# Expert tiles: gates and row numbers go straight into four buffers, and additions wait for all earlier ones only at an expert's first tile

## The chip, the cores and the metric

The kernel runs on one core of a Trainium2 chip. The metric is the time of one execution on the device, in microseconds (us), as the median of several runs. The engines are PE (TensorE; its weight loads are shown as PEld), DVE (VectorE), ACT (ScalarE), POOL (GpSimd) and SP (SyncE, which here only issues DMAs).

## The reference

A vision tower with one layer. 32 images of 384 x 384 are cut into 576 patches each and embedded into 256 numbers per token (18,432 tokens). Then follow an attention-like block with a decay over earlier tokens and a mixture of experts:

```python
h = _L0_tok_ref(x, W, b)
h = h + _L0_attn_ref(_layernorm(h), ...)
h = h + _L0_ffn_ref(_layernorm(h), ...)

# _L0_ffn_ref: E = 6 experts, each token goes to TOP_K = 2 of them
top_w, top_i = jax.lax.top_k(expert_logits, TOP_K)
routing_weights = jax.nn.softmax(top_w, axis=-1)
h1 = jax.nn.relu(jnp.einsum('bsd,edh->bseh', features, expert_w1) + expert_b1)
h2 = jax.nn.relu(jnp.einsum('bseh,ehf->bsef', h1, expert_w2) + expert_b2)
expert_out = jnp.einsum('bsef,efo->bseo', h2, expert_w3) + expert_b3
combined = jnp.sum(sel * routing_weights[..., None], axis=2)
```

## The kernel before

The work has two stages. **Stage A** goes over pairs of images: embedding, attention, layer norms, the router, and at its end each token's row (its normalised numbers as high and low halves, its six gates and its own number) is scattered to the lists of its two experts in DRAM. The sum of embedding and attention is written to the output.

**Stage B**, the expert stage, is the one that the change touches. The lists are read in tiles of 512 rows (BT). There are 77 tiles (btiles): enough for any split of the 36,864 rows over six experts, so the last ones may be dummies, whose rows point past the output. A tile belongs to one expert. DVE works out a table in SBUF with two numbers per tile, the offset in the lists and the expert; engines read them with value_load (`entry`, line 529). Each engine has its own program over the tiles, tied by semaphores; tiles are numbered (i, j), j being 0 or 1, and most buffers and semaphores exist once for each j. The order on each engine is written out by hand, and `tile_loop` (line 495) runs the first double tile, then a hardware loop with three double tiles to a turn (line 499), then the rest:

- SP loads the tile's rows, 528 KB (line 548), once the transposes and the gate copies of the tile two before are done.
- PE: first matrix (`hidden(0)`, line 593, into banks b_tr and b_rt), transposes of the next tile (line 569, b_tok), third matrix of the tile before (`output`, line 608, b_proj), second matrix (`hidden(1)`, line 593, b_w and b_s). At a double tile's start it loads three expert numbers.
- ACT: the two ReLUs (line 649), the high half of the transposed rows (line 640), and the tile before scaled by its gates into og_b (`weighted`, line 658, four pieces of 128 rows).
- DVE: `split(0)` (lines 750 and 752: a cast to f16 and the subtraction of it, twice), `gates` (728 and 730), `copy_low` (714), `out_bias` of the tile before (761), `biases` of the next (721), `keep_gates` (737 and 739), `split(1)`. At a double tile's start it loads three expert numbers.
- POOL: four indirect DMAs for each tile (line 805), each adding 128 rows of 1 KB to the output in DRAM at the rows' own numbers.

`gates` copies the tile's four gates and four row numbers a row out of the loaded rows into small buffers gs_in[j] and num_in[j]; `keep_gates` copies these into gs_b[j] and num_b[j], which ACT and POOL read, and for that it waits until the additions of the same j one double tile before have landed (adds_out[j], 16 for each DMA and so 64 for each tile). POOL waits before each tile's four DMAs until the additions of the tile before have landed, since a token's second expert adds to the same row:

```python
wait(pool, num_ready[j], i)
wait(pool, adds_out[b], a)      # (a, b) is the tile before (i, j)
```

Of the kernel before, what the change touches and what calls it, by code (L numbers as in the profile page):

```python
# [34 lines left out]
D = 256  # L35
E = 6
# [169 lines left out]
def build(nc, x, tok_w, tok_b, decay, mix, wk, wv, wr, wo, rw1, rb1, rw2, rb2, ew1, eb1, ew2, eb2, ew3, eb3,  # L206
# [10 lines left out]
    with ctx:  # L217
# [93 lines left out]
        texp = sb("texp", [1, btiles])  # L311
        table = sb("table", [1, 2, btiles], I32)
        rbase = sb("rbase", [P, E])
# [148 lines left out]
        og_b = [kv_flat[:, i * 4 * D:(i + 1) * 4 * D].rearrange("p (j w) -> p j w", j=4) for i in range(2)]  # L462
        gs_in = [carve(4) for _ in range(2)]
        num_in = [carve(4) for _ in range(2)]
        num_b = [carve(4) for _ in range(2)]
        gs_b = [carve(4) for _ in range(2)]
        bt_bank = b_tok
# [7 lines left out]
        bias_ready = [sig(f"bias_ready{j}", 1) for j in range(2)]  # L475
        gs_got = [sig(f"gs_got{j}", 1) for j in range(2)]
        num_got = [sig(f"num_got{j}", 1) for j in range(2)]
        num_ready = [sig(f"num_ready{j}", 1) for j in range(2)]
# [16 lines left out]
        def tile_loop(eng, body):  # L495

            body(0)
            rounds = (half_tiles - 2) // 3
            with eng.Fori(0, rounds) as i:
                for u in range(3):  # L500
                    body(i * 3 + u + 1)
            for i in range(3 * rounds + 1, half_tiles):
                body(i)

# [27 lines left out]
        def stage_b_sync(sp):  # L532

            sp.wait_ge(table_ready, 2)
            sp.wait_ge(dump_out, 32)
            for e in range(E):
                at = sp.value_load(tails[0:1, e:e + 1], min_val=0, max_val=dummy)
                sp.dma_start(lists[bass.ds(at, BT)], lists[dummy:dummy + BT]).then_inc(tails_out, 16)
            sp.wait_ge(tails_out, 16 * E)
            wait(sp, scat, pairs - 1)  # L540

            def body(i):
                for j in tiles_of(i):
                    at = entry(sp, 0, i, j)

                    wait(sp, bt_done[j], i - 1)
                    wait(sp, num_got[j], i - 1)
                    sp.dma_start(rows_b[j], lists[bass.ds(at, BT)].rearrange("(j p) w -> p j w", p=P)).then_inc(
                        rows_in[j].sem, 16)

            tile_loop(sp, body)
            for j in range(2):
                wait(sp, adds_out[j], last_of(j))

        def stage_b_tensor(pe):
# [54 lines left out]

            def body(i):
                expert = [entry(pe, 1, i, j) for j in tiles_of(i)]
                last = entry(pe, 1, i - 1, 1) if exists(i - 1) else None
                for j in tiles_of(i):
                    a, b = before_tile(i, j)
                    hidden(0, i, j, expert[j])
                    if tile_after(i, j):
                        transposes(*tile_after(i, j))
                    if exists(a):
                        output(a, b, expert[0] if j else last)  # L620
                    hidden(1, i, j, expert[j])

# [3 lines left out]
            wait(pe, h2_ready, pairs - 1)  # L626
            pe.wait_ge(table_ready, 2)
            pe.wait_ge(packs_in, 16 * E)
# [4 lines left out]
        def stage_b_scalar(act):  # L633
            f_ = nc.scalar.activation

            def copy_high(i, j):
                wait(act, bt_done[j], i)
                a, b = before_tile(i, j)
                wait(act, hid_done[0][b], a)
                f_(yt_b[:, 0], bt_bank[0][:].bitcast(F16).rearrange("p (c s) -> p c s", c=2),  # L640
                   ACT.Copy).then_inc(yth_ready[j].sem, 1)

            def relu(m, i, j):
                a, b = before_tile(i, j)
# [7 lines left out]
            def weighted(i, j):  # L652

                wait(act, gs_ready[j], i)
                wait(act, adds_out[j], i - 1)
                for t in range(4):
                    wait(act, o_ready[j], i, t // 2)
                    f_(og_b[j][:, t, :], o_b[:, t, :], ACT.Copy, scale=gs_b[j][:, t:t + 1]).then_inc(
                        og_ready[j].sem, 1)

            def body(i):
                for j in tiles_of(i):
                    a, b = before_tile(i, j)
                    relu(0, i, j)
                    if tile_after(i, j):
                        copy_high(*tile_after(i, j))
                    relu(1, i, j)
                    if exists(a):
                        weighted(a, b)

            wait(act, wkv_done, pairs - 1)
            copy_high(0, 0)
            tile_loop(act, body)
            weighted(*last_tile)

        def stage_b_vector(dve):
# [87 lines left out]

            def body(i):
                expert = [entry(dve, 1, i, j) for j in tiles_of(i)]
                if tile_after(i, 1) and len(expert) == 2:
                    expert.append(entry(dve, 1, i + 1, 0))
                for j in tiles_of(i):
                    a, b = before_tile(i, j)  # L770
                    split(0, i, j)
                    gates(i, j, expert[j])
                    if tile_after(i, j):
                        copy_low(*tile_after(i, j))
                    if exists(a):
                        out_bias(a, b)
                    if tile_after(i, j):
                        biases(*tile_after(i, j), expert[j + 1])
                    keep_gates(i, j)
                    split(1, i, j)  # L780

            wait(dve, sum_done, pairs - 1)
            dve.wait_ge(table_ready, 2)
            dve.sem_inc(dve_hold, 1)
# [7 lines left out]
        def stage_b_pool(pool):  # L792

            for s in h2_out:
                wait(pool, s, pairs - 1)
            pool.wait_ge(dump_out, 32)

            def body(i):
                for j in tiles_of(i):
                    a, b = before_tile(i, j)  # L800
                    wait(pool, num_ready[j], i)
                    wait(pool, adds_out[b], a)
                    for t in range(4):
                        hold(pool, pool_hold, og_ready[j], i, t)
                        nc.gpsimd.indirect_dma_start(  # L805
                            out, bass.IndirectOffsetOnAxis(ap=num_b[j][:, t:t + 1].bitcast(U32), axis=0),
                            og_b[j][:, t, :], None, compute_op=ALU.add).then_inc(adds_out[j].sem, 16)
# [465 lines left out]
        def _(dve):  # L1273
# [264 lines left out]
            v.tensor_copy(idf[:], idi[:])  # L1538
            link(v.tensor_copy(tk[:], tki[:]))
            link(v.tensor_tensor(before[:], before[:], id16[:], ALU.subtract))  # L1540
            for e in range(E):
# [92 lines left out]
        def _(pool):  # L1634
# [68 lines left out]
            def body(p):  # L1703
                for name, n, q in steps(p, pairs):
                    if base_name(name) in do:
# [11 lines left out]
                             channel_multiplier=-1)  # L1717
            g_.iota(tki[:], pattern=[[1, btiles]], base=0, channel_multiplier=0)
            g_.iota(idi[:], pattern=[[P, TILES]], base=0, channel_multiplier=1).then_inc(setup_p, 1)
            pool.wait_ge(amax_ready, 1)  # L1720
# [50 lines left out]
```

## Time and profile before

| | |
|---|---|
| runs, median (lowest to highest) | 2612.79 us (2608.45 to 2618.06, 3 runs) |
| the profiled execution: its time, its span | 2614.93 us, 2613.2 us |
| busy share of the span | PE 84%, DVE 65%, POOL 56%, ACT 45% |
| granted PE clock, mean of the span | 0.942 of full speed |
| adds of stage B (line 805) | 308; the first starts at 1714.8 us, the last at 2606.0 us |
| DMA queue of POOL | 79.34 MB, 17.1% of 16 engines |

Spans on POOL are the profiler's view of its DMA instructions. The profile names for each idle time the event that ended it; where an engine waited for two things the name can be that of the other one. "Issue" is time in which an engine waited for nothing that the profile shows. The chain of waits that ended last is traced back for only 13 us, so stage B has to be read from waits and timelines.

### The profile page before, as it was taken

The numbers are of one execution on the slowest core, as the hardware profiler recorded it, in microseconds if no ns is written. First come the engines' busy times: TensorE is split into PE (matmuls) and PEld (weight loads), VectorE is DVE, ScalarE is ACT, GpSimd is POOL, SyncE is SP. The second block draws the span as 40 slices with busy tenths as digits, with TensorE's granted clock in tenths as the row PEclk, the third lists the DMA queues.
The fourth block names the chain that finished last, engine by engine and source line by source line (L and its number), as shares of the span: only waits on it lengthen the run. The fifth ranks groups of instructions, "written<-read, shape, count | busy, mean of one in ns | idle before, by whom it ended". The sixth has DMA issues, their size and how long they took to land. (4 is left out here: it accounts for less than half of the span.)

```text
span 2613.2 us, 49637 instructions
## 1 busy us (share of the span) xinstructions
PE 2184.1 (84%) x13792; PEld 1679.4 (64%) x13793; DVE 1695.6 (65%) x4257; ACT 1163.8 (45%) x2367; POOL 1461.3 (56%) x1410
## 2 busy tenths in 40 slices
PE   1699999999998999999998986288887787877875
PEld 1588788788887888878877864155444444444443
DVE  5177687778776777768777775265656556565553
ACT  3235444534543544543453452154444444444443
POOL 0225765675575576576566564345556555565555
PEclk9799999999998999999998997599999999999998
DMA  8934553363363363354345131345455554555544
GB/s 260 187 63 90 138 132 103 92 157 95 74 163 91 72 163 100 87 140 126 99 102 131 57 116 50 110 84 97 84 95 89 92 96 85 94 90 90 97 84 64
DMA packets 207343, 276.88 MB, mean 106 GB/s; under 512 B 17857, under 2 KB 195778, under 8 KB 207042
## 3 DMA queue, kind: packets, MB, share of 16 engines
q1 hardware_dynamic: 149058, 196.49, 29.7%
q0 software_dynamic: 58176, 79.34, 17.1%
q14 instruction: 89, 0.73, 0.1%
q8 instruction: 20, 0.33, 0.1%
HBM read 170.61 MB, written 108.39 MB: 107 GB/s over the span
## 5 line engine op out<-in xcount | busy, mean ns | idle before, releaser
L805 POOL DMA_INDIRECT out_rows<-kv,arena x308 | 520.9, 1691 | 402.3 <-DMA out_rows<-kv,arena 180.4
L960 PE MATMUL b_tok<-embed_w,arena 96*128 96x256 f32 (+1 forms) x2304 | 580.9, 411 | 60.2 <-DMA arena<-in_x 52.9
L960 PEld LDWEIGHTS b_tok<-embed_w,arena 96*128 96x128 f32 (+1 forms) x2304 | 539.9, 308 | 77.5 <-issue 53.5
L1696 POOL DMA_INDIRECT expert_lists<-row,posu x288 | 295.9, 1028 | 150.5 <-issue 96.2
L608 PE MATMUL b_proj<-arena,k 128*128 x1848 | 242.3, 293 | 122.8 <-DVE k L750 119.6
L608 PEld LDWEIGHTS b_proj<-arena,k 128*128 128x128 f16 x1848 | 186.8, 104 | 169.0 <-issue 135.9
L649 ACT ACTIVATE arena<-b_w,arena,un 128x512 f32<-128x512 f32 x77 | 59.9, 777 | 425.6 <-PE b_w L593 335.0
L1380 DVE RECIPROCAL gate<-gate 128x288 f32<-128x288 f32 x128 | 246.5, 1936 | 0.5
L1056 PE MATMUL b_w<-dec,kv 128*128 128x288 f32 (+9 forms) x1024 | 240.8, 369 | 2.1 <-DVE gate L1386 2.1
L1662 POOL TENSOR_TENSOR rwl<-gate,rwh 128x288 f16<-128x288 f32 x128 | 97.7, 768 | 222.2 <-ACT rwh L1212 221.9
L752 DVE TENSOR_TENSOR k<-arena,k 128x512 f16<-128x512 f32 x308 | 213.3, 693 | 10.5
L1056 PEld LDWEIGHTS b_w<-dec,kv 128*128 128x128 f32 (+1 forms) x1024 | 174.0, 190 | 69.4 <-issue 44.2
L1302 DVE SCALAR_TENSOR_TENSOR xf<-diff,mixs,y1t 128x384 f32<-128x384 f32 x288 | 203.3, 755 | 18.5 <-POOL diff L1643 15.2
L1656 POOL TENSOR_TENSOR xl<-xf,xh 128x768 f16<-128x768 f32 x96 | 160.7, 1680 | 50.8 <-ACT xh L1191 50.1
L750 DVE CAST k<-arena 128x512 f16<-128x512 f32 x308 | 131.3, 426 | 78.1 <-issue 68.7
L737 DVE COPY arena<-arena 128x4 f32<-128x4 f32 x77 | 13.1, 170 | 258.7 <-DMA out_rows<-kv,arena 258.7
L1144 ACT ACTIVATE y<-h,nm,rs 128x256 f32 (+1 forms) x144 | 80.6, 592 | 181.9 <-POOL nm L1673 175.1
L977 PE MATMUL b_proj<-wh,xh 128*128 128x256 f16 x576 | 158.1, 275 | 1.1
L977 PE MATMUL b_proj<-wh,xl 128*128 128x256 f16 x576 | 158.0, 274 | 0.0
L977 PE MATMUL b_proj<-wl,xh 128*128 128x256 f16 x576 | 157.9, 274 | 0.0
L1191 ACT ACTIVATE xh<-xf 128x768 f16<-128x768 f32 x144 | 120.5, 837 | 70.5 <-DVE xf L1302 57.4
L593 PE MATMUL b_w<-k,arena 128*128 128x512 f16 x462 | 114.1, 383 | 42.0 <-DVE k L750 40.2
(241 smaller groups left out, 4519.7 us busy)
## 6 DMA issues: line engine op xcount, KB each, us to landing
arena<-in_x SPq DMA_DIRECT2D x96, 576.0 KB, 7.9
arena<-in_x SPq DMA_DIRECT2D x96, 564.0 KB, 14.1
arena<-expert_lists SPq DMA_DIRECT2D x77, 528.0 KB, 4.7
out_rows<-h SPq DMA_DIRECT2D x144, 128.0 KB, 7.7
arena<-expert_packages SPq DMA_DIRECT2D x6, 898.0 KB, 9.1
out_rows<-kv,arena POOLq DMA_INDIRECT x308, 4.1
arena<-in_ew SPq DMA_DIRECT2D x18, 256.0 KB, 5.8
expert_lists<-row,posu POOLq DMA_INDIRECT x288, 5.0
```

What stands on the lines that cost most here:

```text
L608: last = mm(dst, l, r, start=(n == 0), stop=(n == 5))
L750: v.tensor_copy(hid_b[m][:, 0, f, :], hid[m][:, f, :]).then_inc(hidh_ready[m][j].sem, 1)
L752: v.tensor_tensor(hid_b[m][:, 1, f, :], hid[m][:, f, :], hid_b[m][:, 0, f, :], ALU.subtract).then_inc(hidl_ready[m][j].sem, 1)
L805: nc.gpsimd.indirect_dma_start(out, bass.IndirectOffsetOnAxis(ap=num_b[j][:, t:t + 1].bitcast(U32), axis=0), og_b[j][:, t, :], None, compu ...
L960: last = mm(bank_[:, 0:D], arena[0:rows, a:a + (P - 1) * PATCH + 1:PATCH], embed_w[0:rows, j, :], start=(j == 0), stop=(j == QS - 1))
L977: last = mm(dst, l, r, start=(i == 0), stop=(i == len(parts) - 1))
L1056: last = mm(b_w[:, lo:HALF], kv[p0:p0 + size, t, fs], dec[p0:p0 + size, s0:s0 + HALF - lo], start=(i == 0), stop=(i == top))
L1191: f(xh[:, i, :, group_slot(n)], xf[:, m % 2], ACT.Copy).then_inc(xh_ready.sem, 1)
L1302: last = v.scalar_tensor_tensor(out_of(g, xf[:, n % 2, c, :]), out_of(g, diff[:, c, :]), mixs[:, i, c:c + 1], at(g, c, 0), ALU.mult, ALU.add)
L1380: v.reciprocal(dst, dst).then_inc(inv_ready.sem, 1)
L1656: g_.tensor_tensor(xl[:, i, :, group_slot(n)], xf[:, (3 * n + i) % 2], xh[:, i, :, group_slot(n)], ALU.subtract).then_inc(xl_pool.sem, 1)
L1696: g_.indirect_dma_start(lists, bass.IndirectOffsetOnAxis(ap=posu[:, i, n:n + 1], axis=0), row[:, n, :], None).then_inc(scat.sem, 16)
```

## The change

- `gates` writes gates and row numbers straight into gs_b and num_b, which now have four buffers each (slot 2 x half + j, half being the double tile's parity). It waits for the additions of the same j two double tiles before. `keep_gates` and the buffers gs_in and num_in are gone, and SP waits for num_ready.
- The table has a third number for each tile: a count that adds_out of the tile before must have reached. For tile n it is 64 times (n-1)//2, which that semaphore reaches when tile n-3 has landed; at an expert's first tile and at dummies it is 64 more, when tile n-1 has landed; it is at least 64. DVE makes it with three more linked operations and one more, and the waits for the table want 3 in place of 2. POOL loads these numbers at each double tile's start.
- `body` gets and hands on the expert in a register: PE and DVE load one expert number for each tile, in the middle of the tile, and two (PE) or one (DVE) at a turn's start.
- A turn of the loop holds four double tiles: nine turns in place of twelve.

```diff
         def tile_loop(eng, body):
 
-            body(0)
-            rounds = (half_tiles - 2) // 3
+            body(0, 0, None)
+            rounds = (half_tiles - 2) // 4
             with eng.Fori(0, rounds) as i:
-                for u in range(3):
-                    body(i * 3 + u + 1)
...
+                e = None
+                for u in range(4):
+                    e = body(i * 4 + u + 1, (u + 1) % 2, e)
...
-            def body(i):
-                expert = [entry(pe, 1, i, j) for j in tiles_of(i)]
-                last = entry(pe, 1, i - 1, 1) if exists(i - 1) else None
...
                 for j in tiles_of(i):
                     a, b = before_tile(i, j)
-                    hidden(0, i, j, expert[j])
...
+                    hidden(0, i, j, this)
+                    after = tile_after(i, j)
+                    coming = entry(pe, 1, *after) if after else None
+                    if after:
+                        transposes(*after)
...
+            link(v.tensor_tensor(fresh[:, 1:], texp[:, 1:], texp[:, 0:btiles - 1], ALU.subtract))
+            link(v.scalar_tensor_tensor(fresh[:, 1:], fresh[:, 1:], 1.0, tge[:, 1:], ALU.min, ALU.max))
+            link(v.scalar_tensor_tensor(fresh[:, 1:], fresh[:, 1:], 16.0 * 4, settled[:, 0:btiles - 1], ALU.mult,
+                                        ALU.add))
+            v.tensor_scalar(table[:, 2, 1:], fresh[:, 1:], 16.0 * 4, None, ALU.max).then_inc(table_ready, 1)
...
-            def gates(i, j, e):
+            def gates(i, j, half, e):
 
                 wait(dve, rows_in[j], i)
-                wait(dve, num_ready[j], i - 1)
-                v.tensor_copy(gs_in[j], rows_b[j][:, :, bass.ds(e + D, 1)].rearrange("p j o -> p (j o)")).then_inc(
-                    gs_got[j].sem, 1)
-                v.tensor_copy(num_in[j].bitcast(U32), rows_b[j][:, :, D + E].bitcast(U32)).then_inc(
-                    num_got[j].sem, 1)
-
-            def keep_gates(i, j):
-
-                wait(dve, gs_got[j], i)
-                wait(dve, adds_out[j], i - 1)
-                v.tensor_copy(gs_b[j], gs_in[j]).then_inc(gs_ready[j].sem, 1)
-                wait(dve, num_got[j], i)
-                v.tensor_copy(num_b[j].bitcast(U32), num_in[j].bitcast(U32)).then_inc(num_ready[j].sem, 1)
+                wait(dve, adds_out[j], i - 2)
+                n = slot(half, j)
+                v.tensor_copy(gs_b[n], rows_b[j][:, :, bass.ds(e + D, 1)].rearrange("p j o -> p (j o)")).then_inc(
+                    gs_ready[j].sem, 1)
+                v.tensor_copy(num_b[n].bitcast(U32), rows_b[j][:, :, D + E].bitcast(U32)).then_inc(
+                    num_ready[j].sem, 1)
...
+            def body(i, half, e):
+                needed = [None if isinstance(i, int) and 2 * i + j == 0 else settled_adds(i, j) for j in tiles_of(i)]
                 for j in tiles_of(i):
                     a, b = before_tile(i, j)
                     wait(pool, num_ready[j], i)
-                    wait(pool, adds_out[b], a)
+                    if needed[j] is not None:
+
+                        pool.wait_ge(adds_out[b].sem, needed[j])
+                        pool.sem_inc(pool_hold, 1)
```

How the instructions stand: DVE inside the loop, tile j = 0, before, from the gate copies to the second split's first cast (ISA and REGISTER_ALU are register work of the sequencer; arena holds the small buffers, k the f16 halves, b_tok and b_proj are banks):

```order
L728 ISA [waits num_ready0,rows_in0]
L728 COPY arena<-arena 128x4
L730 COPY arena<-arena 128x4
L714 COPY arena<-b_tok 128x1024 [waits hid0_done0,bt_done1]
...
L721 ISA [waits o_ready1,hid1_ready1]
L721 COPY arena<-arena 128x260
L156 REGISTER_ALU [waits gs_got0]
L737 COPY arena<-arena 128x4 [waits adds_out0]
L739 COPY arena<-arena 128x4 [waits num_got0]
L750 CAST k<-arena 128x512 [waits o_done1,hid1_ready0]
```

And the same place in the changed kernel:

```order
L746 ISA [waits adds_out0]
L746 COPY arena<-arena 128x4
L748 COPY arena<-arena 128x4
L731 COPY arena<-b_tok 128x1024 [waits hid0_done0,bt_done1]
...
L534 ISA
L534 TENSOR_LOAD table
L534 ISA x2
L738 ISA [waits o_ready1,hid1_ready1]
L738 COPY arena<-arena 128x260
L760 CAST k<-arena 128x512 [waits o_done1,hid1_ready0]
```

The two copies that waited for adds_out ahead of the second split are gone; a wait for adds_out, of an older tile, stands ahead of the first gate copy, and a table load stands ahead of the biases.

PE, before, at the start of a double tile (b_s is the second matrix of the tile before, b_tr the first matrix of this one):

```order
L593 MATMUL b_s<-k,arena 128x512 x2
L499 REGISTER_ALU
L499 COMPARE_AND_BRANCH
L529 TENSOR_LOAD table
L529 ISA x2
L529 TENSOR_LOAD table
L529 ISA x2
L529 TENSOR_LOAD table
L529 ISA x2
L593 ISA [waits hid0_ready1,ytl_ready0,yth_ready0]
L593 MATMUL b_tr<-arena 128x512
```

And the changed kernel's only load of a tile in the middle of a turn, between the first matrix and the next tile's transposes:

```order
L598 MATMUL b_rt<-arena 128x512 x2
L534 ISA
L534 TENSOR_LOAD table
L534 ISA x2
L156 ISA
L574 MATMUL b_tok<-id,arena 128x128 [waits ytl_ready1,yth_ready1,rows_in0]
```

Three loads for two tiles, in one place, have become one for each tile.

## Rows read from the trace of the kernel before

**Rows 1.** Windows: busy time of each engine from the first to the last tile's adds.

```profile
core 0: us, PE busy (x) PEld busy (x) DVE busy (x) ACT busy (x) POOL busy (x), PEclk, DMA share, GB/s
1714.75:2600.40 885.65, 705.94 (x4800) 431.62 (x4797) 510.18 (x1200) 412.41 (x679) 514.68 (x305) 0.96 0.52 90
```

**Rows 2.** Waits, 1714 to 2601 us: who <- for whom: total us, times, longest us.

```profile
DVE arena L737 <- DMA out_rows<-kv,arena: 258.7, 75, 4.9
POOL out_rows L805 <- DMA out_rows<-kv,arena: 180.4, 47, 5.0
...
PE b_proj L608 <- DVE k L750: 119.6, 67, 4.0
...
PEld b_tok L569 <- DMA arena<-expert_lists: 5.2, 13, 0.8
```

**Rows 3.** Timeline of POOL: first and last tile, and two in the middle.

```profile
start us, us, engine line op out<-in xcount [idle before <-releaser]
1714.75 1.62 POOL L805 DMA_INDIRECT out_rows<-kv,arena  x1 [30.40 <-ACT kv L658]
...
2239.54 1.99 POOL L805 DMA_INDIRECT out_rows<-kv,arena  x1 [4.21 <-ACT kv L658]
2241.83 1.77 POOL L805 DMA_INDIRECT out_rows<-kv,arena  x1 [0.30 <-issue]
...
2245.77 1.59 POOL L805 DMA_INDIRECT out_rows<-kv,arena  x1 [0.30 <-issue]
2250.30 1.87 POOL L805 DMA_INDIRECT out_rows<-kv,arena  x1 [2.95 <-DMA out_rows<-kv,arena]
...
2600.38 1.55 POOL L805 DMA_INDIRECT out_rows<-kv,arena  x1 [2.94 <-issue]
```

**Rows 4.** Timeline of DVE over one tile, from a wait for adds to the next.

```profile
2238.75 0.17 DVE L737 COPY arena<-arena 128x4 f32<-128x4 f32 x1 [3.05 <-DMA out_rows<-kv,arena]
...
2238.89 0.42 DVE L750 CAST k<-arena 128x512 f16<-128x512 f32 x1
...
2249.46 0.17 DVE L737 COPY arena<-arena 128x4 f32<-128x4 f32 x1 [3.53 <-DMA out_rows<-kv,arena]
...
2250.67 0.42 DVE L750 CAST k<-arena 128x512 f16<-128x512 f32 x1
2251.12 0.69 DVE L752 TENSOR_TENSOR k<-arena,k 128x512 f16<-128x512 f32 x1
```

**Rows 5.** Timeline of PE: a stretch without waits, and one with them.

```profile
1706.35 1.06 PE L569 MATMUL b_tok<-id,arena 128*128 128x128 f16 x16
1707.24 2.78 PE L608 MATMUL b_proj<-arena,k 128*128 x24
1709.86 1.46 PE L593 MATMUL b_w<-k,arena 128*128 128x512 f16 x6
...
2247.17 1.47 PE L593 MATMUL b_tr<-arena 128*128 128x512 f16 x6 [0.46 <-issue]
...
2249.77 1.06 PE L569 MATMUL b_tok<-id,arena 128*128 128x128 f16 x16
2252.03 2.81 PE L608 MATMUL b_proj<-arena,k 128*128 x24 [1.21 <-DVE k L750]
```

**Rows 6.** Groups of instructions in the expert stage, shapes apart: busy us, mean ns, idle before.

```profile
L805 POOL DMA_INDIRECT out_rows<-kv,arena x305 | 516.2, 1693 | 401.4 <-DMA out_rows<-kv,arena 180.4 <-ACT kv L658 122.4 <-issue 98.6
...
L752 DVE TENSOR_TENSOR k<-arena,k 128x512 f16<-128x512 f32 x301 | 208.5, 693 | 10.3
...
L750 DVE CAST k<-arena 128x512 f16<-128x512 f32 x300 | 127.8, 426 | 71.0 <-issue 68.7 <-ACT arena L649 2.3
```

**Rows 7.** The loads of an expert number from the table, line 529, by engine.

```profile
L529 DVEq TENSOR_LOAD <-table x116: 299/306/747, 1669.3 to 2579.8; - x116
...
L529 PEldq TENSOR_LOAD <-table x116: 296/312/691, 1691.6 to 2583.8; - x116
```

**Rows 8.** Row loads, line 548: time from issue to landing.

```profile
DMA to landing us min/median/max: 3.7/4.7/5.5
```

More of the change, by code:

```diff
@@ L311, in build @@
         texp = sb("texp", [1, btiles])
-        table = sb("table", [1, 2, btiles], I32)
+        settled = sb("settled", [1, btiles + 1])
+        fresh = sb("fresh", [1, btiles])
+        settled_i = sb("settled_i", [1, btiles + 1], I32)
+        table = sb("table", [1, 3, btiles], I32)
         rbase = sb("rbase", [P, E])
@@ L462, in build @@
         og_b = [kv_flat[:, i * 4 * D:(i + 1) * 4 * D].rearrange("p (j w) -> p j w", j=4) for i in range(2)]
[L463 to L466, printed above, removed]
+        num_b = [carve(4) for _ in range(4)]
+        gs_b = [carve(4) for _ in range(4)]
         bt_bank = b_tok
@@ L495, in tile_loop, with slot @@
         def tile_loop(eng, body):
-            body(0)
-            rounds = (half_tiles - 2) // 3
+            body(0, 0, None)
+            rounds = (half_tiles - 2) // 4
             with eng.Fori(0, rounds) as i:
-                for u in range(3):
-                    body(i * 3 + u + 1)
-            for i in range(3 * rounds + 1, half_tiles):
-                body(i)
+                e = None
+                for u in range(4):
+                    e = body(i * 4 + u + 1, (u + 1) % 2, e)
+            e = None
+            for i in range(4 * rounds + 1, half_tiles):
+                e = body(i, i % 2, e)
+        def slot(half, j):
+            return 2 * half + j
         def before_tile(i, j):
@@ L609, in output, with body @@
                     last.then_inc(o_done[j].sem, 1)
-            def body(i):
-                expert = [entry(pe, 1, i, j) for j in tiles_of(i)]
-                last = entry(pe, 1, i - 1, 1) if exists(i - 1) else None
+            def body(i, half, known):
+                if known is None:
+                    known = entry(pe, 1, i - 1, 1) if exists(i - 1) else None, entry(pe, 1, i, 0)
+                last, this = known
                 for j in tiles_of(i):
                     a, b = before_tile(i, j)
-                    hidden(0, i, j, expert[j])
-                    if tile_after(i, j):
-                        transposes(*tile_after(i, j))
+                    hidden(0, i, j, this)
[3 more added lines that the diff above has]
+                        transposes(*after)
                     if exists(a):
-                        output(a, b, expert[0] if j else last)
-                    hidden(1, i, j, expert[j])
+                        output(a, b, last)
+                    hidden(1, i, j, this)
+                    last, this = this, coming
+                return last, this
             wait(pe, pos_ready, pairs - 1)
@@ L650, in relu, with weighted @@
                        bias=bias_b[j][:, 2 * m + f:2 * m + f + 1]).then_inc(hid_ready[m][j].sem, 1)
-            def weighted(i, j):
+            def weighted(i, j, half):
                 wait(act, gs_ready[j], i)
@@ L668, in body @@
                     if exists(a):
-                        weighted(a, b)
+                        weighted(a, b, half if j else 1 - half)
             wait(act, wkv_done, pairs - 1)
@@ L673, in stage_b_scalar @@
             tile_loop(act, body)
-            weighted(*last_tile)
+            weighted(*last_tile, last_tile[0] % 2)
         def stage_b_vector(dve):
@@ L763, in out_bias, with body @@
                                            ALU.mult, ALU.add).then_inc(o_ready[j].sem, 1)
[L765 to L768, printed above, removed]
+            def body(i, half, e):
+                this = entry(dve, 1, i, 0) if e is None else e
                 for j in tiles_of(i):
@@ L771, in body @@
                     split(0, i, j)
-                    gates(i, j, expert[j])
-                    if tile_after(i, j):
-                        copy_low(*tile_after(i, j))
+                    gates(i, j, half, this)
+                    after = tile_after(i, j)
+                    if after:
+                        copy_low(*after)
                     if exists(a):
                         out_bias(a, b)
-                    if tile_after(i, j):
-                        biases(*tile_after(i, j), expert[j + 1])
-                    keep_gates(i, j)
+                    if after:
+                        this = entry(dve, 1, *after)
+                        biases(*after, this)
                     split(1, i, j)
+                return this
             wait(dve, sum_done, pairs - 1)
-            dve.wait_ge(table_ready, 2)
+            dve.wait_ge(table_ready, 3)
             dve.sem_inc(dve_hold, 1)
@@ L796, in stage_b_pool, with settled_adds, body @@
             pool.wait_ge(dump_out, 32)
-            def body(i):
+            pool.wait_ge(table_ready, 3)
+            def settled_adds(i, j):
+                n = 2 * i + j
+                at = table[0:1, 2, n:n + 1] if isinstance(i, int) else table[0:1, 2, bass.ds(n, 1)]
+                return pool.value_load(at, min_val=64, max_val=64 * btiles)
+            def body(i, half, e):
+                needed = [None if isinstance(i, int) and 2 * i + j == 0 else settled_adds(i, j) for j in tiles_of(i)]
                 for j in tiles_of(i):
```

17 lines of the change are left out of this document (9 added, 8 removed).

## The prediction

> **What bounds the kernel now.** I read the windows first. From the first tile's adds to the last tile's, stage B takes 885.65 us, and no engine is full: PE is busy 705.94 of it, POOL 514.68, DVE 510.18, ACT 412.41 [rows 1]. So it is a chain of waits that sets the pace, and the waits say which one: DVE at line 737 (`keep_gates`) waits 75 times for landed adds, 258.7 us, and POOL waits at line 805 for them [rows 2]. The timeline of POOL shows the chain whole. Between the first adds of the first tile (1714.75) and of the last (2600.38) lie 76 tiles, 885.63 us, so one tile takes **11.65 us** [rows 3]. In tile 2239.54 the four DMAs are issued by 2247.36 (2245.77 + 1.59); DVE is let go by their landing at 2249.46, and POOL's next tile starts at 2250.30 [rows 3, 4]. The mean instruction on POOL is 1.693 us [rows 6] and the idle time between two is 0.30, so four take 4 x 1.693 + 3 x 0.30 = 7.67 us. The other 11.65 - 7.67 = **3.98 us** of each tile are landing and restart. POOL's work and its wait fill the period to the last hundredth: the adds are a serial chain, for every tile.
>
> The label "ACT" at 2239.54 does not speak against it: DVE was released by adds at 2238.75, 0.79 us before [rows 3, 4], and at 2250.30 the distance is 0.84. PE is the follower. It waits for DVE's casts at line 608, 119.6 us in 67 times [rows 2], as at 2252.03, because `split(1)` stands behind `keep_gates` on DVE: copy at 2249.46, casts after it, then the matmuls [rows 4, 5].
>
> **What a tile costs once the chain is gone.** Each tile but those at an expert's start waits only for adds three tiles back. Three tiles are over 26 us at any period below; the adds need 11.65. That wait is free, and so is that of `gates`, four tiles back. ACT's wait in `weighted` for the adds of two tiles before remains. It asks that issue, landing and restart (11.65) fit into two periods (over 17); some 6 us are spare.
>
> PE. First matrix: from 2247.17 to the next transposes at 2249.77 is 2.60; the second matrix is as long. The transposes from 1706.35 to 1707.24 are 0.89, the third matrix from 1707.24 to 1709.86 is 2.62 [rows 5]. Sum 2.60 + 2.60 + 0.89 + 2.62 = **8.71 us** without a gap. The granted clock was 0.96 in this stage [rows 1], that is 2.4 GHz with some stretches at 1.2; at the same mean, 8.71 / 0.96 = 9.07. PE will stand less, which speaks for a little less.
>
> Loads of experts. Before, PE loads three numbers in one place, and 0.46 us of idle remains in front of 2247.17, with "issue" [rows 5]. One takes 0.312 [rows 7] plus register work. Since 3 x 0.312 = 0.94 is already more than 0.46, a good part is hidden by matmuls queued ahead. One load at a time then costs between 0 (it hides behind the first matrix, 2.60) and 0.46 on a tile; I take 0.1. On DVE one load, 0.306 [rows 7], in front of a copy that waits for `out_bias` anyway, costs nothing; behind it DVE is not full.
>
> DVE. It is busy 510.18 / 76 = 6.71 a tile; two tiny copies go (0.17 each by the first of them [rows 4]), so 6.4. It no longer stands in `keep_gates`. Two splits of 2 x (0.43 + 0.69) [rows 6] are 4.5 of it, and each is wanted by PE 3.5 us after the matmuls that it follows (0.89 + 2.62): a ReLU and two splits, near 2.5, fit. ACT: 412.41 / 76 = 5.4.
>
> POOL. Four issues at 1.693 + 0.30 are 7.97. Some are longer: 1.99 where 1.55 is the shortest. If all were, 4 x 2.29 = 9.16. Its two loads for a double tile (as DVE's, 0.306 each and register work) run ahead while DMAs are being built; if nothing hid them they would add about 0.7 a tile, 8.7 in all.
>
> One thing speaks against the change: on the same core, casts on DVE stretch the adds. The add at 2250.30 takes 1.87 with a cast at 2250.67 (0.42) and a subtraction at 2251.12 (0.69) inside it [rows 3, 4]: 0.32 over 1.55, less than the cast alone and nothing for the subtraction. So I price the contention at what four casts a tile already cost, with 9.16 as the bound. The Trainium skill, SBUF — State Buffer, section "SBUF: two separate sides", says that GpSimd and certain DVE operations (two-port modes, or two SBUF inputs against a GpSimd operation that reads SBUF) exclude each other for a whole instruction, and that building descriptors on GpSimd stalls with it; by it the sum would be the third rival's below, by the rows it is 7.97. The trace agrees that casts stretch the adds, by 0.32 here, and disagrees on the subtraction, which overlaps without effect.
>
> Rows. SP loads the rows of the tile after next once `gates` is done, and landing takes 4.7 us, 3.7 to 5.5 [rows 8]. After the first matrix come a ReLU and the split (about 2.2, and up to 1.2 more if `weighted`, near 1.7 on ACT, stands ahead of the ReLU), the issue (0.3) and the landing: 2.2 + 0.3 + 4.7 = 7.2 to 2.2 + 1.2 + 0.3 + 5.5 = 9.2. PE wants them one period after that matrix. Already now PE waits for them 13 times, 5.2 us [rows 2], with gates held late. DMA engines, 0.52 busy now [rows 1], would be at 0.52 x 11.65 / 9.2 = 0.66, so landings will be at the long end. The period is then the larger of PE's 9.07 + 0.1 and this: I take **9.2 us**.
>
> At a first tile of an expert (five) and at some two dummies POOL still pays 3.98. With 9.2 - 7.97 = 1.2 us spare a tile and the 6 us spare at ACT it catches up, so the five cost nothing; at the end, after which nothing catches up, and for the start, where a pipeline fills as before, I add 7 us. The table's four operations, 0.3 to 0.5 us each, stand before the row loads, which wait for the last scatters anyway: nothing. Fewer turns: nothing. Stage A: nothing changes.
>
> **Sum**: 76 x (11.65 - 9.2) = 186, less 7 is 179. Against the profiled execution, 2614.93 - 179 = 2436 us; its own time is 2 us above the median of the runs, so **2434 us**.
>
> **The rivals.**
> 1. *PE alone bounds*, without gaps and with a nearly full clock: 8.75 us. 76 x 2.9 = 220, less 7: 2400. For it: the stretches of PE without waits. Against: PE's waits for rows.
> 2. *A second bound above PE*: rows later than 5.5 us, because adds and row loads now always overlap, or POOL at 9.16 plus loads. 10.1 us: 76 x 1.55 = 118, less 7: 2502. For it: the 13 waits.
> 3. *Slower: the port between DVE and POOL.* If every cast and every subtraction stopped an add in full, a tile on POOL would be 4 x (1.55 + 0.30) + 4 x 0.43 + 4 x 0.69 = 11.88, and with fewer idle stretches of DVE nothing would fall between. That is 76 x 0.23 = 17 us more, and 7 at the ends: 2637. It decides from a mean stretch of 11.65 / 4 - 0.30 - 1.55 = 1.06 us for each add on; this one would be 1.12. Against: 0.32 measured with both inside.
> 4. *The change does not take the wait away*: the loaded count asks for the tile before each time (the first-tile mark set everywhere). Then the chain of 11.65 stays; DVE is freed, but POOL is not: 2613, up to 0.7 a tile more for the loads.
>
> **The numbers.** The forecast has a chance of 0.65 with a range of its own from 2410 to 2470; rival 1 has 0.08, rival 2 0.19, rival 3 0.04, rival 4 0.04. A measurement of this kernel can tell about 0.5% (13 us) from no change. Faster: 0.65 + 0.08 + 0.19 = 0.92; same 0.04; slower 0.04. The range that leaves out no more than 2 in 10 reaches from rival 1's time to rival 2's: 2398 to 2508.
>
> **What would show it.** Right: adds of neighbouring tiles about 9.2 us apart, with POOL idle for ACT, not for DMAs, except some seven times; line 737 gone and no wait of DVE for adds; PE's idle share in stage B down from 20% to below 8%, what is left named row loads or "issue". Wrong: mean issues on POOL above 2.0 us (rival 3, or 2); PE waiting for row loads at most tiles (rival 2); POOL waiting for landings at every tile (rival 4).

## The result, and the profile after

| | before | after |
|---|---|---|
| median of the runs (lowest to highest) | 2613.38 us (2608.45 to 2618.06, 4 runs) | 2391.76 us (2383.24 to 2394.99, 4 runs) |
| ratio, 95% interval | | 0.9146 (0.9124 to 0.9168) |
| span of the profiled execution | 2613.2 us | 2393.1 us |

The changed kernel is 221.6 us faster. Forecast were 2434 us with a range from 2398 to 2508, so the sign and the cause of the gain were right, and the gain was 42 us larger than said. What bounds the kernel afterwards was not forecast rightly: the time lies 6 us below the range, nearest to the rival "PE alone bounds" (2400 us), which had a chance of 0.08.

The windows of the changed kernel, from its first to its last tile's adds and in the middle of the stage:

```profile
core 0: us, PE busy (x) PEld busy (x) DVE busy (x) ACT busy (x) POOL busy (x), PEclk, DMA share, GB/s
1715.50:2380.04 664.54, 655.13 (x4799) 420.11 (x4797) 512.60 (x1051) 407.09 (x680) 494.07 (x304) 1.00 0.69 120
1900.00:2100.00 200.00, 199.60 (x1464) 127.82 (x1462) 156.36 (x322) 123.62 (x206) 148.72 (x93) 1.00 0.69 122
```

The stage has gone from 885.6 us [rows 1] to 664.5: 221 us, the whole gain. PE is busy 655.13 of 664.54 us, 98.6%, where it was 80%, and its granted clock is 1.00 where it was 0.96. DMA engines are busy 0.69 of the time instead of 0.52. One tile takes 664.51 / 76 = **8.74 us**. The timeline of POOL shows the first tile, an expert's start, two tiles in the middle and the last (start, duration, engine, line, operation, idle time before it and what ended that):

```profile
1715.53 1.71 POOL L826 DMA_INDIRECT out_rows<-kv,arena  x1 [30.39 <-ACT kv L668]
...
1861.13 1.55 POOL L826 DMA_INDIRECT out_rows<-kv,arena  x1 [0.30 <-issue]
1865.70 1.55 POOL L826 DMA_INDIRECT out_rows<-kv,arena  x1 [3.02 <-issue]
...
1873.38 1.56 POOL L826 DMA_INDIRECT out_rows<-kv,arena  x1 [0.30 <-ACT kv L668]
...
2021.24 1.61 POOL L826 DMA_INDIRECT out_rows<-kv,arena  x1 [1.29 <-ACT kv L668]
2023.16 1.77 POOL L826 DMA_INDIRECT out_rows<-kv,arena  x1 [0.30 <-issue]
...
2027.09 1.56 POOL L826 DMA_INDIRECT out_rows<-kv,arena  x1 [0.30 <-issue]
2029.93 1.61 POOL L826 DMA_INDIRECT out_rows<-kv,arena  x1 [1.28 <-ACT kv L668]
...
2380.04 1.55 POOL L826 DMA_INDIRECT out_rows<-kv,arena  x1 [2.97 <-issue]
```

2029.93 - 2021.24 = 8.69, against 10.76 in [rows 3], and what ends POOL's idle time is ACT. At 1865.70 an expert's first tile waits for landings, 3.02 us (the profile puts it down to "issue"), and by 1873.38 there is no idle time but 0.30 in front of an instruction: the delay is caught up. PE has no idle time left:

```profile
2021.66 1.06 PE L574 MATMUL b_tok<-id,arena 128*128 128x128 f16 x16
2022.55 2.78 PE L613 MATMUL b_proj<-arena,k 128*128 x24
2025.17 1.46 PE L598 MATMUL b_w<-k,arena 128*128 128x512 f16 x6
2026.47 1.46 PE L598 MATMUL b_s<-k,arena 128*128 128x512 f16 x6
2027.76 1.46 PE L598 MATMUL b_tr<-arena 128*128 128x512 f16 x6
2029.06 1.46 PE L598 MATMUL b_rt<-arena 128*128 128x512 f16 x6
2030.35 1.06 PE L574 MATMUL b_tok<-id,arena 128*128 128x128 f16 x16
```

From 2021.66 to 2030.35 is one tile, 8.69 us, with the lengths of [rows 5] (0.89, 2.62, 2 x 1.30, 2 x 1.30) and no gap. The waits of the stage, to be held against [rows 2]:

```profile
DVE k L760 <- ACT arena L659: 109.1, 142, 1.2
...
POOL out_rows L826 <- DMA out_rows<-kv,arena: 11.0, 36, 0.3
...
PE b_proj L613 <- DVE k L760: 2.3, 1, 2.3
PEld b_tok L574 <- DMA arena<-expert_lists: 1.5, 6, 0.5
```

DVE's 258.7 us of waiting for adds are gone, POOL's 180.4 are 11.0 (beside 3.0 to 3.6 us at each of eight tiles, under "issue"), PE's 119.6 for DVE are 2.3. DVE now waits for ACT's ReLUs, which costs nothing, as PE does not wait.

### The profile page after: what moved, and what is told of

It reads as the page before. It is cut to its first block and busy times, and to the rows that moved or that the text cites. A ratio compares the mean times of both kernels' runs of the same rounds, so it can differ in the third digit from the quotient of the medians.

```text
span 2393.1 us, 49523 instructions
## 1 busy us (share of the span) xinstructions
PE 2134.2 (89%) x13792; PEld 1668.3 (70%) x13793; DVE 1698.4 (71%) x4108; ACT 1158.8 (48%) x2367; POOL 1440.9 (60%) x1412
## 5 line engine op out<-in xcount | busy, mean ns | idle before, releaser
L826 POOL DMA_INDIRECT out_rows<-kv,arena x308 | 500.3, 1624 | 201.7 <-ACT kv L668 104.1
L613 PE MATMUL b_proj<-arena,k 128*128 x1848 | 215.9, 274 | 2.3 <-DVE k L760 2.3
L613 PEld LDWEIGHTS b_proj<-arena,k 128*128 128x128 f16 x1848 | 178.2, 98 | 22.9 <-issue 2.8
L1301 DVE BATCH_NORM_STATS2 st<-h 128x6 f32 (+1 forms) x144 | 57.5, 419 | 133.0 <-ACT h L1158 114.8
L1415 DVE SCALAR_TENSOR_TENSOR h<-b_proj,un,h 128x256 f32 (+1 forms) x144 | 63.7, 467 | 114.2 <-PE b_proj L998 58.4
```

Source lines behind the costliest of these rows:

```text
L613: last = mm(dst, l, r, start=(n == 0), stop=(n == 5))
L826: nc.gpsimd.indirect_dma_start(out, bass.IndirectOffsetOnAxis(ap=num_b[slot(half, j)][:, t:t + 1].bitcast(U32), axis=0), og_b[j][:, t, :], ...
```

## The experiments

All times are medians; the changed kernel's 2391.76 us is the mark. "A tile" is the time between the first and the last tile's first add over 76.

**One wait at a time.** Neither of the next two runs differs from its neighbours by one wait alone: the first keeps the changed kernel's loads and turn, the second those of the kernel before. Here the changed kernel keeps everything but POOL's rule (the loads of the counts go too):

```diff
-                    if needed[j] is not None:
-
-                        pool.wait_ge(adds_out[b].sem, needed[j])
-                        pool.sem_inc(pool_hold, 1)
+                    wait(pool, adds_out[b], a)
```

> The changed kernel, but POOL waits before each tile until the adds of the tile before have landed, as the kernel before does; buffers, registers and the turn of the loop stay changed. Theory (the adds are a serial chain): issue 7.4 to 7.7, landing and restart 3.9, so 11.3 to 11.65 us a tile and 2590 to 2615 us in all; PE waits for the third matrix again and its granted clock in the expert stage falls from 1.00 to about 0.96. Rival (the freed DVE and the loads carry the gain): 2392 to 2450 us.

Measured: 2549.0 us (ratio to before 0.9739, 0.9722 to 0.9757), 10.86 us a tile. The serial chain is back, and PE's clock with it:

```profile
2104.09 1.56 POOL L822 DMA_INDIRECT out_rows<-kv,arena  x1 [3.50 <-DMA out_rows<-kv,arena]
2105.95 1.55 POOL L822 DMA_INDIRECT out_rows<-kv,arena  x1 [0.30 <-issue]
...
2109.70 1.56 POOL L822 DMA_INDIRECT out_rows<-kv,arena  x1 [0.30 <-issue]
2115.11 1.57 POOL L822 DMA_INDIRECT out_rows<-kv,arena  x1 [3.85 <-DMA out_rows<-kv,arena]
```
```profile
1715.00:2540.00 825.00, 687.21 (x4769) 422.56 (x4766) 522.42 (x1047) 410.64 (x675) 479.09 (x305) 0.96 0.57 96
```
```profile
POOL out_rows L822 <- DMA out_rows<-kv,arena: 246.0, 68, 4.7
...
ACT kv L668 <- DMA out_rows<-kv,arena: 150.5, 70, 8.4
...
PE b_w L598 <- DVE k L760: 103.1, 53, 2.6
```

So 157 of the 222 us need this wait gone. Both theories missed the time: it is 68 us faster than before. The chain is the same but shorter. Issue is 7.22 us a tile in the mean of the trace (7.68 before), landing and restart 3.64 (3.97 before). The mean instruction is 1.576 us against 1.693. By the traces the adds are issued faster because they begin with less of a subtraction of DVE left. In the kernel before, the same landing lets DVE go and POOL too, and an add that begins during a subtraction of `split` is held until that has ended:

```profile
2241.48 0.69 DVE L752 TENSOR_TENSOR k<-arena,k 128x512 f16<-128x512 f32 x1
2250.06 0.69 DVE L752 TENSOR_TENSOR k<-arena,k 128x512 f16<-128x512 f32 x1
```

The add at 2241.83 begins with 0.34 us of a subtraction left and takes 1.77 us, the one at 2250.30 with 0.45 left and takes 1.87 [rows 3]: both end 1.42 to 1.43 us after the subtraction. In that trace 142 adds begin with more than 0.15 us left, 0.39 in the mean, and all of them end 1.43 to 1.59 us after it; they hold 39 of the 42 us that the 308 adds take beyond 1.556 us each. Here 61 begin so, with 0.18 left in the mean. What shortened the landings was not tested.

The other half, the kernel before with POOL's new rule and its table:

```diff
+                needed = [None if isinstance(i, int) and 2 * i + j == 0 else settled_adds(i, j) for j in tiles_of(i)]
...
-                    wait(pool, adds_out[b], a)
+                    if needed[j] is not None:
+
+                        pool.wait_ge(adds_out[b].sem, needed[j])
+                        pool.sem_inc(pool_hold, 1)
```

> The kernel before, but POOL waits for all earlier adds only at an expert's first tile; the two-step gate buffers with their wait on DVE, the loads and the turn stay as before. Theory: POOL is free, but DVE still waits in keep_gates for the adds of two tiles before and holds the second split back. That loop (issue 7.4 + landing 3, split 2.3, matmuls and ReLUs some 7, scaling, over two tiles) gives 10.2 to 10.7 us a tile: 2500 to 2540 us. Rival (the wait on POOL was all of it): about 9.0 us a tile, 2410 us.

Measured: 2567.05 us (0.9806, 0.9781 to 0.983), 11.03 us a tile: 50 us faster than the kernel before in the same series (2616.99 us), where 77 to 117 were expected, and far from the rival. POOL waits for ACT at every tile, and DVE for landed adds at every second one:

```profile
2083.51 1.61 POOL L824 DMA_INDIRECT out_rows<-kv,arena  x1 [5.66 <-ACT kv L661]
...
2092.21 1.55 POOL L824 DMA_INDIRECT out_rows<-kv,arena  x1 [1.28 <-ACT kv L661]
...
2105.12 1.61 POOL L824 DMA_INDIRECT out_rows<-kv,arena  x1 [5.62 <-ACT kv L661]
...
2113.81 1.55 POOL L824 DMA_INDIRECT out_rows<-kv,arena  x1 [1.29 <-ACT kv L661]
```
```profile
POOL out_rows L824 <- ACT kv L661: 239.8, 59, 30.3
...
DVE arena L745 <- DMA out_rows<-kv,arena: 128.5, 35, 4.5
```

The tiles come in pairs, here 8.69 us and then 12.91. The loop from the adds of one tile over `keep_gates`, the second split, the third matrix and the scaling to the adds two tiles on takes 21.6 us there and 22.1 in the mean (2 x 11.03), not the 20.4 to 21.4 that I had put together from its pieces; that it is this loop is read from the waits, no run varied its pieces. The two halves give 50 and 68 us, both together 222: while one wait stays, it sets the pace nearly alone. The loads in one place, which the second run keeps, are worth some 27 of the 175 us between it and the changed kernel, as the next runs show.

**The loads in one place.** PE and DVE load three expert numbers at a double tile's start, as before:

```diff
-                if known is None:
-                    known = entry(pe, 1, i - 1, 1) if exists(i - 1) else None, entry(pe, 1, i, 0)
-                last, this = known
+                expert = [entry(pe, 1, i, j) for j in tiles_of(i)]
+                before_last = entry(pe, 1, i - 1, 1) if exists(i - 1) else None
...
-                this = entry(dve, 1, i, 0) if e is None else e
+                expert = [entry(dve, 1, i, j) for j in tiles_of(i)]
+                if tile_after(i, 1) and len(expert) == 2:
+                    expert.append(entry(dve, 1, i + 1, 0))
```

> The changed kernel, but PE and DVE load three expert numbers in one place at each double tile's start, as before. Theory (one load hides behind queued matmuls, three don't): PE idles 0.4 to 0.6 us for two tiles, 38 x 0.5 = 19 us more than the changed kernel: 2405 to 2418 us. Rival (loads are hidden in either place): 2392 us.

Measured: 2466.07 us (0.9425, 0.9407 to 0.9443), 74 us more than the changed kernel, four times what was expected. Two things are in it. One is the expected gap on PE at each double tile; the other was not foreseen: DVE stands at eight of the nine branches of the loop (the last one leaves it), 7.84 us at the one shown, and PE after it.

```profile
2027.37 2.74 PE L598 MATMUL b_w<-k,arena 128*128 128x512 f16 x6 [5.11 <-DVE k L755]
...
2040.89 1.47 PE L598 MATMUL b_tr<-arena 128*128 128x512 f16 x6 [0.53 <-issue]
```
```profile
2016.32 0.69 DVE L757 TENSOR_TENSOR k<-arena,k 128x512 f16<-128x512 f32 x1
2024.86 0.52 DVE L755 CAST k<-arena 128x512 f16<-128x512 f32 x1 [7.84 <-issue]
```
```profile
q14 instruction: 46, 0.38, 0.2%
```

In those 7.84 us DVE's sequencer does nothing for 3.6 us behind the branch (2.9 to 3.7 at the eight) and for 2.1 us five instructions later (1.6 to 2.1); the rest is the three loads. The queue of instruction packets moved 46 of them in the stage, where the changed kernel moves 7. Four runs tell a long turn from loads at a branch: the first was put on record beside this one, the others after its trace.

The turn of the loop alone, on the changed kernel (18 turns for 9):

```diff
-            rounds = (half_tiles - 2) // 4
+            rounds = (half_tiles - 2) // 2
             with eng.Fori(0, rounds) as i:
                 e = None
-                for u in range(4):
-                    e = body(i * 4 + u + 1, (u + 1) % 2, e)
+                for u in range(2):
+                    e = body(i * 2 + u + 1, (u + 1) % 2, e)
```

> The changed kernel with two double tiles in a turn of the loop in place of four: 18 turns in place of 9. Theory (a turn costs at most one more load on PE, which hides): within 3 us of the changed kernel. Rival (a turn's branch and fetch are exposed, 0.5 us or more each): 5 us or more slower.

Measured: 2394.78 us (0.9155, 0.9137 to 0.9174), an interval that overlaps the changed kernel's. Nine more branches cost 3 us by the medians, which the spread of the runs doesn't tell from nothing.

The loads together, with that short turn:

> Three loads in one place as in the run with the loads together, but with two double tiles in a turn of the loop. There DVE stood 3.6 and 2.1 us without an instruction behind each branch, in a turn of 265 records where the changed kernel has 256, and more instruction packets were fetched. Theory (the turn's length in instructions costs 7 us a turn, the loads themselves 0.6 to 0.7 us for a double tile): no such gaps, 2392 + 37 x 0.65 = 2410 to 2420 us. Rival (the loads at a branch cost the 7 us, whatever the length): twice the turns, 2500 us and more.

Measured: 2418.82 us (0.9241, 0.9216 to 0.9266), 4 instruction packets, no gap behind a branch. So the loads in one place cost 27 us, or 0.7 a double tile, and the long turn 47.

The changed kernel with eight double tiles in a turn (`// 8`, `range(8)`), whose loads stand apart:

> The changed kernel with eight double tiles in a turn of the loop: four turns in place of nine, about 512 records of DVE in one. Theory (a turn that is longer than what DVE's sequencer keeps is fetched again at its branch): 4 to 7 us at each of four branches, 2405 to 2425 us, with a gap behind the branch on DVE. Rival (only loads and branches cost): 2392 us or a little less.

Measured: 2413.22 us (0.9227, 0.9205 to 0.9249), 21 us more than with four. DVE has gaps behind three of the four branches (the last one leaves the loop), 48 instruction packets were moved, and POOL's period there is 15.80, 14.74 and 15.76 us in place of 8.69. These 21 us are not DVE's alone: PE, in a turn of 2,534 trace records, stands 2.8 to 3.3 us behind its own branches, which come first, and ACT 1.6 to 2.5.

```profile
2002.58 1.03 PE L598 MATMUL b_tr<-arena 128*128 128x512 f16 x2 [5.38 <-issue]
```
```profile
1998.50 0.69 DVE L762 TENSOR_TENSOR k<-arena,k 128x512 f16<-128x512 f32 x1
2006.35 0.70 DVE L760 CAST k<-arena 128x512 f16<-128x512 f32 x1 [7.16 <-ACT arena L659]
```
```profile
q14 instruction: 48, 0.39, 0.2%
```

In both kernels, whose loops begin at the same record of DVE (5,853 stand before them), its second gap came five instructions behind the branch's target, which pointed to blocks. The last of these runs only moves the loop:

```diff
-            dve.sem_inc(dve_hold, 1)
+            for _ in range(13):
+                dve.sem_inc(dve_hold, 1)
             first = entry(dve, 1, 0, 0)
```

> The run with the loads together and four double tiles in a turn (265 instructions of DVE), with twelve more semaphore increments on DVE in front of the loop, and nothing else. In both runs with gaps, DVE stood for a second time five instructions behind the branch's target. If instructions come in blocks of 256 and DVE's sequencer keeps two, the loop began some five instructions before a block's end and touched three blocks (5 + 256 + 4); begun twelve later it touches two. Theory: the gaps of 3.5 and 2 us are gone, 2413 to 2422 us, as with the short turn. Rival (the loop's length alone, or the loads beside a branch): 2460 to 2470 us, as without the twelve.

Measured: 2416.03 us (0.9234, 0.9206 to 0.9262): 50 us faster than the same kernel without the twelve, with 6 instruction packets where that one had 46.

```profile
q14 instruction: 6, 0.05, 0.0%
```

The place of the loop decided, not its length alone and not the loads. The changed kernel's loop has 256 instructions on DVE and begins behind the same 5,853 records as the two with gaps; it has none.

**Rows and the next bounds.** In the changed kernel the gate copies, which let SP issue the next row load, are moved behind `out_bias`:

```diff
                     split(0, i, j)
-                    gates(i, j, half, this)
                     after = tile_after(i, j)
                     if after:
                         copy_low(*after)
                     if exists(a):
                         out_bias(a, b)
+                    gates(i, j, half, this)
```

> The changed kernel, but DVE copies gates and row numbers behind out_bias, so that SP issues the row loads about 2.0 us later. In the changed kernel's trace rows land 0.9 us (median) before PE wants them. Theory (rows are the next bound, with 0.9 us to spare, which is where the prediction went wrong): 9.7 to 10.0 us a tile, 76 x 1.15 = 87 us more: 2465 to 2490 us, and PE waits for rows at nearly every tile. Rival (there is more slack than the trace says, for example since PE catches up): under 2420 us.

Measured: 2455.65 us (0.9401, 0.9332 to 0.947), 9.63 us a tile. It costs 64 us, and the time lies 9 us below the theory's low end:

```profile
PEld b_tok L574 <- DMA arena<-expert_lists: 86.6, 69, 4.0
...
PE b_tok L574 <- DMA arena<-expert_lists: 52.2, 60, 3.5
```
```profile
1715.00:2440.00 725.00, 661.61 (x4754) 410.88 (x4752) 521.45 (x1045) 410.60 (x675) 488.79 (x302) 1.00 0.67 109
```

PE waits for rows at nearly every tile. By the two traces SP issues the row loads 4.93 us behind the start of a tile's transposes in place of 3.27 (medians), 1.66 later and not 2.0. That costs 0.86 us in the median tile (9.55 for 8.69), so 0.8 was to spare in the changed kernel, which agrees with the 0.9 read from its trace. (Its clock stayed at 1.00, although PE was idle 63 of the 725 us.)

The other way, ahead of the first split:

```diff
-                    split(0, i, j)
                     gates(i, j, half, this)
+                    split(0, i, j)
```

> The changed kernel, but DVE copies gates and row numbers ahead of the first split, so that the row loads go out some 2 us earlier. Theory (PE is the only bound left): same time, 2385 to 2395 us, slack of the rows near 3 us. Rival (late rows still cost the 0.05 us a tile between the mean of 8.74 and 8.69): 3 to 4 us faster.

Measured: 2393.72 us (0.9164, 0.9098 to 0.9229). Nothing: rows cost the changed kernel no time.

Last, less work for PE. The products of the activations' low halves are left out in the second and the third matrix, so these kernels compute a rougher result:

```diff
-                             for lx, lw in ((0, 0), (0, 1), (1, 0))]
+                             for lx, lw in ((0, 0), (0, 1), (1, 0))[:2 if m else 3]]
...
-                                 for lx, lw in ((0, 0), (0, 1), (1, 0))]
+                                 for lx, lw in ((0, 0), (0, 1))]
```

> The changed kernel without the products of the low halves of the activations in the second and third matrix: 4 of 12 matmuls of 512 columns and 8 of 24 of 256 fewer, 4 x 0.216 + 8 x 0.109 = 1.74 us less of PE's 8.69. Theory (PE alone bounds at 8.69; behind it come the row loads at 7.6 to 7.8 and POOL at 4 x 1.55 to 1.77 + 4 x 0.30 = 7.7): 7.7 to 8.0 us a tile, 2313 to 2340 us, PE waits for rows. Rival (the rows or POOL are already the bound at 8.7): no change.

> As the run with less PE work, with the gate copies ahead of the first split, so that rows come some 2 us earlier. Theory (rows were the second bound): a little faster than that run, 7.6 to 7.8 us a tile, and now POOL has no idle time but its 0.30 us. Rival (POOL, or the loop over DVE and ACT, was the second bound): the same time as that run.

Measured: 2338.95 us (0.8937, 0.8912 to 0.8962) and, with early gates, 2339.95 us (0.8941, 0.898 at the upper end, 0.8903 at the lower); medians of a tile 7.72 and 7.64 us. Of 1.74 us less work 0.97 came through in the median tile: PE was the bound at 8.69 and is not at 7.7. In the mean a tile takes 8.02 and 8.09 us, since the 3 us that POOL waits at an expert's first tile are no longer caught up. Of the two candidates behind PE, POOL is the one:

```profile
2012.51 1.77 POOL L826 DMA_INDIRECT out_rows<-kv,arena  x1 [0.30 <-ACT kv L668]
2014.58 1.59 POOL L826 DMA_INDIRECT out_rows<-kv,arena  x1 [0.30 <-issue]
2016.48 1.56 POOL L826 DMA_INDIRECT out_rows<-kv,arena  x1 [0.30 <-issue]
2018.35 1.80 POOL L826 DMA_INDIRECT out_rows<-kv,arena  x1 [0.30 <-issue]
2020.45 1.58 POOL L826 DMA_INDIRECT out_rows<-kv,arena  x1 [0.30 <-ACT kv L668]
```

It issues without a pause but its 0.30 us: four adds are 7.7. In the first of the two runs the rows had no slack either: PE waited for them at most tiles, as expected, and they landed 0.05 us before it wanted them in the median. In the second they landed 2.8 us before, and it was not faster. So the second expectation's theory, that rows alone were next, is wrong.

## Why the prediction was right and wrong

- *The adds are a serial chain for every tile*: right, shown by the two runs with one wait each (2549 and 2567 us). The prediction named POOL's wait and DVE's `keep_gates` as its two ends, but not that either of them alone keeps most of the time.
- *PE's work is 8.71 us without a gap*: right; the rows give 8.69.
- *8.71 / 0.96 = 9.07 at the stage's clock*: wrong. In the kernel before, 18 stretches of the stage were granted 1.2 GHz, each behind a wait of PE of 1.9 to 4.0 us; in the changed kernel one is, at 2371.3 us, near the end, and the mean is 1.00. I had written that PE would stand less, and took the clock over all the same. It is worth 0.36 us a tile.
- *The period is then the larger of PE's 9.07 + 0.1 and this: I take 9.2 us*: this is the step that failed, and it failed on both sides. PE's side was too long by the clock, 9.17 for 8.69, and would have given nearly the same 9.2 without the rows. The other side put the row loads at the long end of 7.2 to 9.2 us, because DMA engines would be fuller. They are (0.69), but the landing stayed at 4.6 us in the median (4.7 before), and `gates` is done 3.0 us after the first matrix:

```profile
2024.55 0.16 DVE L748 COPY arena<-arena 128x4 uint32<-128x4 uint32 x1
```
```profile
DMA to landing us min/median/max: 3.7/4.6/5.5
```

  2024.71 - 2021.66 = 3.05, 0.22 to the issue, 4.6 to land: 7.9 of the 8.69 that PE takes. 9.2 - 8.74 = 0.46 us a tile is 35 of the 42 us missed. The run with late gates shows that rows do bound once they come more than 0.8 us later.
- *Less 7 us at the ends*: wrong. The first add starts 0.8 us later than before and after the last tile's first add come 13.1 us (12.8 before). The waits at the first two tiles, the experts' starts and the last dummy are in the mean: 8.74 against 8.69, 4 us in all. This is the rest of the 42. Without these 7 us the rival "PE alone bounds" says 2393, which is what was measured, to 1 us.
- *One load at a time costs 0.1 us, three together some 0.46*: close for the first, too low for the second. 27 us for 37 double tiles is 0.7 of them in one place, and apart they leave PE no gap.
- *Fewer turns: nothing*: right for the changed kernel, and by the place of its loop alone, as the runs on it show.
- *Casts stretch the adds, and nothing for the subtraction*: misread, the other way round. The 1.87 us at 2250.30 come from the subtraction that was running when the add began, at 2250.06, and not from the cast at 2250.67; the subtraction that began later, inside the add, cost nothing. In the kernel before, 147 adds began while neither was running, 26 of them with casts or subtractions behind their start, and none took more than 1.62 us. The price stood all the same, since it was the measured mean: this is luck, not a right reading. With it falls the prediction's sentence that the trace disagrees on the subtraction with the page of the Trainium skill that it cites.
- *The port (rival 3)*: as a time it fell. What holds an add up is for the most part a subtraction that runs when the add begins, and in the changed kernel 75 of 308 adds begin with more than 0.15 us of one left. With DVE at 77% of the time the mean issue is 1.625 us, shorter than the 1.693 before. PE, not the port, was what stood behind the chain.
- *The range* reached from one rival's time to the other's, so that its lower end, 2398, lay only 2 us below the time of the faster rival (2400) and gave it no room of its own.

## What to carry to other kernels

When a wait goes that was paid in every step, the engine behind it comes to its own floor: sum its instructions' starts, not their busy time, and do not carry over the clock that was granted while it waited. Take each wait away alone before you credit one of them; two waits on the same event can hide each other, and here the parts gave 68 and 50 us where the pair gave 222. When a loop's body is unrolled further, look behind the branch in the trace of every sequencer, and at the count of instruction packets.

## What the runs showed of the hardware

- Instruction fetch. A turn of 265 instructions on DVE stood 2.9 to 3.7 and 1.6 to 2.1 us at its branch, with 46 instruction packets moved in the stage; begun twelve instructions later it stood not at all, with 6 packets. A turn of 256 at the first place did not gap, one of 504 did. The Trainium skill, Runtime: NRT & Kernel Launch, section "Instruction fetch mechanics", says that a sequencer other than PE's holds 512 instructions in two blocks of 256, and that a branch to a block outside them must fetch it. The runs agree: with a start five instructions before a block's end, which is inferred from the place of the second gap, 256 fit and 265 reach a third block. PE's turn of 1,274 trace records did not gap; its turn of 2,534 stood 2.8 to 3.3 us.
- The clock. In the same stage the mean granted was 0.96 before and 0.96 with the wait on POOL kept, where PE waited for DVE's splits, and 1.00 in the changed kernel and with late rows. With the loads together it fell to 1.2 GHz eight times, each behind the gap at the loop's branch.
- Adds and subtractions. The indirect DMA instruction on POOL is 1.55 us alone. When it begins while DVE subtracts (two inputs in SBUF, 128x512), it ends 1.43 us after the subtraction does: in 74 of 75 such adds of the changed kernel and 60 of 61 with the wait on POOL kept, to 0.05 us, and in the kernel before it grows to 2.21 us at most. An add that begins during a cast takes 1.60 us in the mean (17 in the changed kernel, 1.74 at most). What begins after the add does, cast or subtraction, hardly lengthens it (1.62 us at most before, 1.73 in the changed kernel, over 147 and 205 adds). This is read from the traces; no run moved the subtractions for it. DVE's load does not decide how often an add is held: 142 times before, with DVE busy 58% of the stage, and 75 after, with 77%.
